# Two transposes of the closing feed-forward moved behind the first product of the sixth and seventh part

## The chip, the cores and the metric

The kernel runs on the 8 cores of one Trainium2 chip. The batch of 16 sequences (1024 rows of 256 numbers each) is split over the cores, two sequences to a core, and no core needs another. The metric is the device time in microseconds (us) of the slowest core, so a change counts when it moves that core.

## The reference

A transformer block in which each half is normalised before and after ("sandwich"):

```python
x = x + layernorm(attention(layernorm(x)))        # 16 heads of 16, causal
x = x + layernorm(ffn(layernorm(x)))
def ffn(x):                                       # 256 -> 1024 -> 256
    h = relu(x @ quantise(W1).T + b1)             # weights rounded to -1, 0, 1
    return h @ quantise(W2).T + b2
```

The layer norm takes the mean and the variance of each row of 256. All of it is in 32-bit floats.

## The kernel before

A program written by hand for each engine, with semaphores between them. Each core's work is a list of items in four segments (`opening`, `first`, `last`, `closing`); every engine walks the same list and issues, in that order, the instructions of an item that are its own. The table `PLAN` gives each item a slot; `put` appends it to the slot's list, and the slots are read one after the other. Within one slot the order is that of `PLAN`'s entries, so that an item of `ffn` stands ahead of one of `tail`. A larger number in `PLAN` therefore moves an item back on all engines that take part in it, and an engine that waits at one item issues nothing that stands behind it.

The change is in `closing`, the end, in which only the feed-forward of the last sequence is left. Its 1024 rows are four quarters q0 to q3 of 256 rows. For each quarter the hidden layer is worked in four parts of 256 hidden units, so there are sixteen parts u0 to u15 (u0 to u3 belong to q0, u4 to u7 to q1, and so on; the sixth is u5, the seventh u6). A part goes through these steps:

- TensorE (PE): first product, hidden units from the normalised rows (L1552, eight matmuls into `ring_a`)
- ScalarE (ACT), for two parts VectorE: bias and ReLU into `r` (L730, L728)
- ACT: the high half `h_hi` of `r` (L744), VectorE (DVE): the rest `h_lo` (L752)
- PE: second product, four matmuls with `h_hi` and four with `h_lo` (L1570), all parts of a quarter into the one bank `facc`
- after the quarter's last part, DVE takes `facc` away with the bias (L1316); only then may the next quarter's second product start, which PE waits for as `y2_ready`. Then follow the statistics (DVE, L1345, L1352), the reciprocal root (GpSimd, POOL, L1068 to L1074), the normalisation (ACT, L826; for the last quarter DVE, L824) and the residual (L769)

The first product reads rows that are transposed and split in a high and a low half. For q0 and q1 that is done before the closing segment's products; for q2 and q3 (the last chunk) it is done amid them: ACT normalises into `hat_y` (L826), PE transposes into a bank of `ring_d` (the item `yq`, L1481, four matmuls), ACT takes the high half `xT_hi` (L1137) and DVE the low half `xT_lo` (L1267). They are first read by the first product of u8 (q2) and of u12 (q3). The helpers that set the slots:

```python
def tail(d, first, second, o0, o1, *pieces):
    ...
    for q, at in ((2, pieces[:6]), (3, pieces[6:])):
        ...
        put(at[5], ("yq", d, q))
        put(at[5] + LO_LAG, ("lo", "yq", d, q))     # LO_LAG = 1: DVE's low half

def ffn(d, c, first, step, hhi, hlo, ffn0, ffn1, y2, out):
    for n in range(8):
        u, m = 8 * c + n, first + step * n
        put(m, ("hid0", d, u), ("hid", d, u))       # first product, ReLU
        put(m + hhi, ("hhi", d, u))
        put(m + hlo, ("hlo", d, u))
        put(m + ffn0, ("ffn", d, u, 0))
```

With `first` 12 and `step` 5.2 the first product of u5 has slot 38 and that of u6 slot 43; `hlo` of u3 has slot 36 and of u4 slot 41; DVE's taking of q0 out of `facc` has slot 42.

Of the kernel before, what the change touches and what calls it, by code (L numbers as in the profile page):

```python
# [177 lines left out]
        ("acc", -1, 1): (-7, 4),  # L178
        ("ffn", -1, 0): (12, 5.2, 3, 9, 12, 12, 15, 24),
        ("ffn", -1, 1): (51, 6.1, 5, 8, 15, 15, 15, 30),  # L180
        ("tail", -1): (14, 14, 17, 21, 20, 24, 27, 29, 32, 35, 22, 31, 32, 35, 37, 42),
    },
}

# [1417 lines left out]
```

## Time and profile before

| | us |
|---|---|
| median of 3 runs | 423.79 |
| lowest, highest run | 422.04, 423.91 |
| the profiled execution | 422.0 |
| its span on the slowest core (core 1) | 420.4 |
| spans of the eight cores | 417.0 to 420.4 |
| PE busy | 378.9 (90%) |
| DVE busy | 326.4 (78%) |
| ACT busy | 266.9 (63%) |
| POOL busy | 179.5 (43%) |

The span runs from the first to the last instruction of a core, the profiled execution's own time is 1.6 us longer. Busy time says which engine has most to do over the whole span; what the change is worth hangs on some 15 us of it, from about 380 us on, which the rows further below show one by one. "Granted clock" (PEclk) is the share of TensorE's full clock of 2.4 GHz that the profile shows for a stretch; 0.50 is the lower level, 1.2 GHz.

### The profile page before, as it was taken

The page shows a single profiled execution, that of the slowest core. Times are in us where ns is not written, and L with a number is a line of the kernel's source. Part 1 is how long each engine was busy: PE and PEld are TensorE (multiplying, and loading weights), DVE is VectorE, ACT ScalarE, POOL GpSimd, SP SyncE. Part 2 cuts the span into 40 slices and gives each one's busy share as a digit, 9 for nine tenths or more (in the row PEclk, how much of TensorE's full clock was granted, in tenths as well). Part 3 has the DMA queues.
Part 4 walks back from the last instruction along what each step waited for, and adds up shares of the span by engine and source line. Part 5 has one row for each costly group of instructions (what it writes and reads, how often), then busy time and mean ns, then how long its engine had stood idle before and what let it go on. Part 6 is the DMA issues. An engine that isn't in the chain of part 4 may idle for free.

```text
span 420.4 us, 10914 instructions; the slowest of 8 cores (417.0 to 420.4 us)
## 1 busy us (share of the span) xinstructions
PE 378.9 (90%) x2943; PEld 234.0 (56%) x2943; DVE 326.4 (78%) x705; ACT 266.9 (63%) x586; POOL 179.5 (43%) x274
## 2 busy tenths in 40 slices
PE   5687887999999999999998899999999998797991
PEld 5675634444346555543574455656667662286991
DVE  2869896899999868798878899898698755566763
ACT  0564056765976787686767786855665758648861
POOL 4791215286875724402215644114363335514242
PEclk9699999999999999999999999999999999998997
DMA  6754263022112003202320211023201000100011
GB/s 175 195 127 95 62 149 48 0 74 78 30 57 80 3 6 86 66 3 79 104 79 0 67 51 40 3 78 116 67 1 52 2 3 2 52 2 0 3 51 50
DMA packets 27826, 23.49 MB, mean 56 GB/s; under 512 B 6474, under 2 KB 27402, under 8 KB 27770
## 3 DMA queue, kind: packets, MB, share of 16 engines
q1 hardware_dynamic: 27418, 22.34, 19.6%
q0 software_dynamic: 352, 0.46, 0.5%
q8 instruction: 28, 0.46, 0.4%
q14 instruction: 28, 0.23, 0.2%
HBM read 7.74 MB, written 2.10 MB: 23 GB/s over the span
## 4 chain that ended last, share of the span: by engine, by line
PE 57%; SPq 11%; DVE 10%; issue 7%; POOL 5%; DMA 5%; ACT 3%; ACTq 0%; DVEq 0%; POOLq 0%
PE acc L1437 11%; PE ring_d L1458 11%; PE ring_a L1421 10%; SPq L862 10%; PE ring_a L1552 6%; PE facc L1570 5%; PE ring_d L1381 3%; PE ring_d L1514 3%; DVE pm L1223 2%; DVE stats L1345 2%; DMA qst<-nmT 2%; POOL rstd L1071 2%; PE facc L1458 2%; PE ring_d L1498 2%; DMA xin<-x 1%
## 5 line engine op out<-in xcount | busy, mean ns | idle before, releaser
L1130 ACT ACTIVATE probs<-ring_a 128x512 f32<-128x512 f32 (+3 forms) x384 | 167.6, 494 | 82.3 <-PE ring_a L1421 81.4
L1223 DVE TENSOR_REDUCE pm<-ring_d 128x1 f32<-128x512 f32 (+3 forms) x256 | 158.0, 655 | 21.1 <-PE ring_d L1458 20.1
L1421 PE MATMUL ring_a<-qst,kst 99*128 99x512 bf16 (+3 forms) x384 | 118.2, 327 | 7.5 <-ACT probs L1130 3.6
L1458 PE MATMUL ring_d<-kst,qst 96*128 96x512 bf16 (+4 forms) x484 | 92.1, 275 | 7.2 <-DVE pm L1223 2.5
L1057 POOL TENSOR_SCALAR_AFFINE_SELECT probs<-probs 128x512 f32<-128x512 f32 x64 | 42.4, 663 | 88.3 <-ACT probs L1130 85.0
L1437 PE MATMUL acc<-probs,v 128*17 128x512 f32 (+3 forms) x768 | 77.5, 490 | 0.1
L1458 PEld LDWEIGHTS ring_d<-kst,qst 96*128 96x128 bf16 (+1 forms) x484 | 37.1, 97 | 51.0 <-issue 39.2
L1421 PEld LDWEIGHTS ring_a<-qst,kst 99*128 99x128 bf16 x384 | 35.6, 97 | 47.7 <-issue 36.2
L1223 DVE TENSOR_REDUCE pm<-facc 128x1 f32<-128x512 f32 (+3 forms) x48 | 31.4, 654 | 2.5 <-PE facc L1458 2.3
L730 ACT ACTIVATE r<-ring_a,b_col 128x256 f32<-128x256 f32 x54 | 22.5, 468 | 16.0 <-PE ring_a L1552 15.6
L1068 POOL TENSOR_SCALAR var<-mv 128x2 f32<-128x2 f32 (+1 forms) x20 | 6.6, 332 | 60.3 <-DVE mv L1352 60.1
L752 DVE TENSOR_TENSOR h_lo<-r,h_hi 128x512 fp32r<-128x512 f32 x32 | 24.4, 764 | 5.9 <-ACT h_hi L744 5.7
L1437 PEld LDWEIGHTS acc<-probs,v 128*17 128x17 f32 x768 | 14.5, 96 | 21.7 <-issue 17.0
L1570 PE MATMUL facc<-w2T,h_lo 128*128 128x256 f32 x128 | 23.0, 302 | 1.3 <-DVE h_lo L752 1.0
L1570 PE MATMUL facc<-w2T,h_hi 128*128 128x256 f32 x128 | 22.9, 302 | 0.5 <-ACT h_hi L744 0.4
L1345 DVE BATCH_NORM_STATS2 stats<-y 128x6 f32<-128x256 f32 x48 | 17.9, 416 | 4.5 <-POOL y L765 3.0
L1400 PE MATMUL ring_a<-ident_bf 128*128 128x128 bf16 x205 | 18.8, 261 | 2.3 <-POOL ident_bf L992 2.3
L1071 POOL TENSOR_TENSOR rstd<-var,half_neg 128x2 f32<-128x2 f32 (+1 forms) x22 | 20.6, 936 | 0.0
L1570 PEld LDWEIGHTS facc<-w2T,h_lo 128*128 128x128 f32 x128 | 18.2, 191 | 3.6 <-issue 2.8
L1458 PE MATMUL facc<-kst,qst 96*128 96x128 bf16 (+4 forms) x92 | 17.9, 272 | 2.5 <-DMA qst<-qc 1.3
L1570 PEld LDWEIGHTS facc<-w2T,h_hi 128*128 128x128 f32 x128 | 18.3, 194 | 2.7 <-issue 1.8
L742 POOL CAST h_hi<-r 128x512 fp32r<-128x512 f32 x16 | 10.6, 662 | 20.9 <-ACT r L730 13.7
(176 smaller groups left out, 604.9 us busy)
## 6 DMA issues: line engine op xcount, KB each, us to landing
qst<-qc SPq DMA_DIRECT2D x93, 64.0 KB, 3.1
kst<-kc SPq DMA_DIRECT2D x92, 64.0 KB, 3.0
xin<-x SPq DMA_DIRECT2D x4, 512.0 KB, 6.3
xin<-x SPq DMA_DIRECT2D x2, 1024.0 KB, 5.6
out<-y SPq DMA_DIRECT2D x3, 512.0 KB, 3.6
y<-L_ffn_W SPq DMA_DIRECT2D x1, 1024.0 KB, 10.2
vst<-L_attn_W_qkv SPq DMA_DIRECT2D x6, 128.0 KB, 5.5
hat_y<-L_ffn_W SPq DMA_DIRECT2D x1, 512.0 KB, 11.5
```

The source lines that it names most:

```text
L752: ops.tensor_tensor(h_lo[:, u % HB, :, :], r[:, u % RB, :, :], h_hi[:, u % HB, :, :].bitcast(F32), ALU.subtract).then_inc(h_lo_done, 1)
L862: eng.dma_start(dst, src[heads, term, cols]).then_inc(done, 16)
L1057: nc.gpsimd.affine_select(out=diag, in_=diag, compare_op=ALU.is_ge, fill=0.0, base=0, pattern=[[0, GROUP], [1, P]], channel_multiplier=-1) ...
L1071: nc.gpsimd.tensor_tensor(rstd[:, e, 0:t], var[:, e, 0:t], half_neg[:, 0:t], ALU.pow).then_inc(ln_sems["rstd"][k], 1)
L1130: nc.scalar.activation(probs[seg.buffer(g, s) % PT][:, j, columns(s, off)], bank[:, off:BANK], ACT.Exp, scale=SCALE).then_inc(a_taken, 1)
L1223: nc.vector.tensor_reduce(pm[:, k0 // BANK, i, js[0]:js[-1] + 1], bank[:, 0:w * len(js)].rearrange("p (j w) -> p j w", w=w), AX_X, ALU.max ...
L1345: op = nc.vector.bn_stats(stats[:, e, i, :], src[:, t0 + i, :])
L1421: nc.tensor.matmul(bank[:, off:BANK], kst[g % 2][0:ROWS, j, P * kt:P * (kt + 1)], qst[g % 2][0:ROWS, c, j, off:BANK], start=True, stop=Tru ...
L1437: mm = nc.tensor.matmul(acc[QUAD * j:QUAD * j + HD + 1, off:BANK], v[:, kt, GROUP * (g % NG) + j, 0:HD + 1], probs[seg.buffer(g, s) % PT][ ...
L1458: mm = nc.tensor.matmul(bank[:, n * w + x0:n * w + x1], qst[g % 2][0:rows, i // CT, j, P * (i % CT):P * (i % CT + 1)], kst[g % 2][0:rows, ...
L1552: mm = nc.tensor.matmul(bank[:, QT * i:QT * (i + 1)], w1T[:, k, P * f:P * (f + 1)], a[:, k, cols], start=(n == 0 and k == 0), stop=(n == 1 ...
L1570: mm = nc.tensor.matmul(facc[:, D * t:D * (t + 1)], h[:, u % HB, i, P * t:P * (t + 1)], w2T[:, f, :], start=(f == 0 and not low and t == 0 ...
```

## The change

```diff
-        ("tail", -1): (14, 14, 17, 21, 20, 24, 27, 29, 32, 35, 22, 31, 32, 35, 37, 42),
+        ("tail", -1): (14, 14, 17, 21, 20, 24, 27, 29, 32, 38, 22, 31, 32, 35, 37, 43),
```

The two numbers are the slots of the items `yq` of q2 (35, now 38) and of q3 (42, now 43). Both now share a slot with a first product that stands ahead of them there.

On PE, in the closing segment, from the second product of u2 on (`aT_hi`, `aT_lo` are the rows of q0 and q1, `hat_y` those of q2 and then q3). Before:

```order
L1570 MATMUL facc<-w2T,h_hi 128x256 x4
L1570 MATMUL facc<-w2T,h_lo 128x256 x4
L1481 MATMUL ring_d<-ident,hat_y 128x128 x4
L1552 MATMUL ring_a<-aT_hi,w1T 128x256 x2
L1552 MATMUL ring_a<-aT_lo,w1T 128x256 x2
L1552 MATMUL ring_a<-aT_hi,w1T 128x256 x2
L1552 MATMUL ring_a<-aT_lo,w1T 128x256 x2
L1570 MATMUL facc<-w2T,h_hi 128x256 x4
L1570 MATMUL facc<-w2T,h_lo 128x256 x4
L1481 MATMUL ring_d<-ident,hat_y 128x128 x4
```

The transposes of q2 stand ahead of u5's first product, and u3's second product follows it. In the same place on PE, now:

```order
L1570 MATMUL facc<-w2T,h_hi 128x256 x4
L1570 MATMUL facc<-w2T,h_lo 128x256 x4
L1552 MATMUL ring_a<-aT_hi,w1T 128x256 x2
L1552 MATMUL ring_a<-aT_lo,w1T 128x256 x2
L1552 MATMUL ring_a<-aT_hi,w1T 128x256 x2
L1552 MATMUL ring_a<-aT_lo,w1T 128x256 x2
L1481 MATMUL ring_d<-ident,hat_y 128x128 x4
L1570 MATMUL facc<-w2T,h_hi 128x256 x4
L1570 MATMUL facc<-w2T,h_lo 128x256 x4
```

The eight matmuls of u5's first product changed places with q2's four transposes; in the same way u6's first product now stands ahead of q3's transposes and not behind them.

On ACT, in the same stretch, from the high half of u4 on (the `hat_y` row is the normalisation of q3, the `xT_hi` rows take the transposes of q2 and q3, the `r` rows are the ReLUs of u5 and u6). Before:

```order
L744 ACTIVATE h_hi<-r 128x512
L1137 ACTIVATE xT_hi<-ring_d 128x2x256
L826 ACTIVATE hat_y<-y,shift,rstd 128x256 x2
L730 ACTIVATE r<-ring_a,b_col 128x256 x2
L740 NO_OP
L744 ACTIVATE h_hi<-r 128x512
L1137 ACTIVATE xT_hi<-ring_d 128x2x256
L730 ACTIVATE r<-ring_a,b_col 128x256 x2
```

Taking q2's transposes away is the first thing behind u4's high half. In the same place on ACT, now:

```order
L744 ACTIVATE h_hi<-r 128x512
L826 ACTIVATE hat_y<-y,shift,rstd 128x256 x2
L730 ACTIVATE r<-ring_a,b_col 128x256 x2
L1137 ACTIVATE xT_hi<-ring_d 128x2x256
L740 NO_OP
L744 ACTIVATE h_hi<-r 128x512
L730 ACTIVATE r<-ring_a,b_col 128x256 x2
L1137 ACTIVATE xT_hi<-ring_d 128x2x256
```

The first `xT_hi` stands behind the normalisation of q3 and the ReLU of u5, the second behind the ReLU of u6.

DVE's order is unchanged. There the rows from the low half of u3 on, the same before and now, are:

```order
L752 TENSOR_TENSOR h_lo<-r,h_hi 128x512
L1267 TENSOR_TENSOR xT_lo<-ring_d,xT_hi 128x2x256
L752 TENSOR_TENSOR h_lo<-r,h_hi 128x512
L1316 TENSOR_TENSOR y<-facc,b_row 128x512
L1345 BN_STATS stats<-y 128x6 x2
L1350 NO_OP
L1352 BN_AGGR mv<-stats 128x2 x2
L1267 TENSOR_TENSOR xT_lo<-ring_d,xT_hi 128x2x256
```

Nothing moved here: the low half of q2's transposes stands ahead of u4's low half and of the taking of q0 out of `facc`, although its slot went from 36 to 39. POOL's and SyncE's lists are unchanged too, and no DMA is issued by the moved items.

## Rows read from the trace of the kernel before

**Rows 1.** Stages of core 1: stretch, length, busy time (x instructions), PEclk, DMA share, GB/s.
```profile
core 1: us, PE busy (x) PEld busy (x) DVE busy (x) ACT busy (x) POOL busy (x), PEclk, DMA share, GB/s
378.00:384.00 6.00, 3.76 (x28) 3.21 (x26) 4.78 (x13) 5.26 (x12) 3.65 (x9) 1.00 0.00 0
...
400.00:410.00 10.00, 9.82 (x82) 9.53 (x81) 6.47 (x12) 6.82 (x15) 4.39 (x8) 1.00 0.16 54
```

**Rows 2.** Timeline of core 1: start, us, engine, line, out<-in, count [idle before <-releaser].
```profile
381.23 0.69 DVE L752 TENSOR_TENSOR h_lo<-r,h_hi 128x512 fp32r<-128x512 f32 x1
...
382.07 0.72 PE L1570 MATMUL facc<-w2T,h_lo 128*128 128x256 f32 x4 [0.66 <-DVE h_lo L752]
...
384.65 0.97 PE L1481 MATMUL ring_d<-ident,hat_y 128*128 128x128 f32 x4 [1.86 <-ACT hat_y L826]
...
385.72 0.60 ACT L1137 ACTIVATE xT_hi<-ring_d 128x512 fp32r<-128x512 f32 x1 [0.70 <-PE ring_d L1481]
...
386.42 0.69 DVE L1267 TENSOR_TENSOR xT_lo<-ring_d,xT_hi 128x512 fp32r<-128x512 f32 x1 [1.41 <-ACT xT_hi L1137]
...
386.50 1.09 ACT L826 ACTIVATE hat_y<-y,shift,rstd 128x256 f32<-128x256 f32 x2 [0.18 <-POOL shift L1074]
...
387.03 0.68 DVE L752 TENSOR_TENSOR h_lo<-r,h_hi 128x512 fp32r<-128x512 f32 x1
...
387.49 0.83 ACT L730 ACTIVATE r<-ring_a,b_col 128x256 f32<-128x256 f32 x2
...
387.98 0.74 PE L1570 MATMUL facc<-w2T,h_lo 128*128 128x256 f32 x4
...
388.90 0.69 DVE L1316 TENSOR_TENSOR y<-facc,b_row 128x512 f32<-128x512 f32 x1 [1.19 <-PE facc L1570]
...
389.95 0.64 PE L1570 MATMUL facc<-w2T,h_hi 128*128 128x256 f32 x4
```

**Rows 3.** Chain of waits that ended last, core 1: start, us, what.
```profile
394.99 1.30 DVE h_lo L752
396.30 0.14 issue
396.43 0.71 PE facc L1570 x4
...
401.34 0.96 PE ring_a L1552 x8
402.30 0.95 PE facc L1570 x8
```

**Rows 4.** Granted clock around the wait, core 0 and core 2: columns as in Rows 1.
```profile
core 0: us, PE busy (x) PEld busy (x) DVE busy (x) ACT busy (x) POOL busy (x), PEclk, DMA share, GB/s
382.00:389.00 7.00, 6.12 (x39) 6.15 (x40) 3.99 (x11) 5.39 (x12) 1.61 (x4) 0.76 0.00 0
...
core 2: us, PE busy (x) PEld busy (x) DVE busy (x) ACT busy (x) POOL busy (x), PEclk, DMA share, GB/s
382.00:389.00 7.00, 6.23 (x52) 6.08 (x53) 4.84 (x10) 5.55 (x13) 3.00 (x8) 1.00 0.00 0
```

**Rows 5.** Timeline of core 2 in the same place: columns as in Rows 2.
```profile
382.21 0.63 PE L1481 MATMUL ring_d<-ident,hat_y 128*128 128x128 f32 x4 [1.87 <-ACT hat_y L826]
...
384.11 0.64 PE L1570 MATMUL facc<-w2T,h_lo 128*128 128x256 f32 x4
384.25 0.68 DVE L752 TENSOR_TENSOR h_lo<-r,h_hi 128x512 fp32r<-128x512 f32 x1
384.92 0.69 DVE L1316 TENSOR_TENSOR y<-facc,b_row 128x512 f32<-128x512 f32 x1
...
385.30 0.63 PE L1481 MATMUL ring_d<-ident,hat_y 128*128 128x128 f32 x4 [0.56 <-ACT hat_y L826]
...
386.72 0.63 PE L1570 MATMUL facc<-w2T,h_hi 128*128 128x256 f32 x4
```

**Rows 6.** Spans of two cores and their mean granted clock.
```profile
core 1: 420.4 us, clock 0.978
core 2: 417.0 us, clock 0.981
```

## The prediction

> **What bounds the kernel now.** I read the spans of the cores first, then the stages of the closing segment, the timeline of the slowest core around the moved transposes, the chain of waits behind them, and last the same place on a core whose clock did not fall. The reader is to see four things.
>
> First, core 1 sets the time, with 420.4 us against 417.0 on core 2 [rows 6]; the profiled execution took 422.0, which is 1.6 more than core 1's span. Second, PE is the bound of the closing segment, but not everywhere: between 400 and 410 it is busy 9.82 of 10 us, between 378 and 384 only 3.76 of 6 [rows 1]. Third, the longest idle stretch of PE there is the one that this change aims at: u2's second product ends at 382.07 + 0.72 = 382.79, and PE then stands still for 1.86 us, until ACT has normalised q2 and the transposes can start at 384.65 [rows 2]. Call that start T. Fourth, on core 1 the transposes take 0.97 us, on core 2 the same four take 0.63 [rows 2, 5]: behind the same wait the granted clock fell on core 1 and not on core 2. Over 382 to 389 us it is 0.76 on core 0 and 1.00 on core 2 [rows 4]; four of the eight cores (0, 1, 4, 5) show such a fall there, each behind the same wait.
>
> **The change part by part.** *What PE gains.* Nothing is removed or added; eight matmuls change places with four, twice. The first product of u5 needs only rows that are long there, so it moves into the idle stretch: 382.79 + 0.96 at full clock [rows 3] = 383.75. The transposes still wait for ACT until T = 384.65, so the wait shrinks from 1.86 to 0.90 us. With the clock up, transposes (0.63), u3's second product (0.95) and u6's first product (0.96) then end at 387.19 [rows 3, 5]. The transposes of q3 start 3.09 us behind those of q2 on core 2, where they wait for ACT's normalisation of q3 [rows 5]. That normalisation hangs on POOL [rows 2] and not on PE, so it stays, and they start at 387.74 and end at 388.37.
>
> *What ACT loses.* Before, ACT took q2's transposes away at 385.72, in a hole ahead of q3's normalisation at 386.50 [rows 2]. Now that item stands behind this normalisation and behind u5's ReLU. The normalisation can't go earlier, since its releaser is POOL. So the ReLU stays at 387.49, ends 0.83 later, at 388.32, and only then comes `xT_hi`: 388.32 to 388.92, a move by 2.60 us. It is free on PE's side, since u8's first product is four parts away.
>
> *What that does to DVE.* This is the term that decides. DVE's order is unchanged, and `xT_lo` of q2 stands there ahead of u4's low half and ahead of the taking of q0 out of `facc`. DVE starts `xT_lo` 0.10 us behind ACT's end (385.72 + 0.60 = 386.32, start at 386.42), u4's low half 0.61 later [rows 2], and the taking 0.67 behind that where nothing else holds it [rows 5]. Now: `xT_lo` at 389.02, the low half at 389.63, the taking at 390.30, done at 390.99. Before, it started at 388.90 [rows 2] as soon as u3's second product was done. So the edit turns a wait for PE into a wait for ACT that ends 1.40 us later.
>
> *What that does to PE.* u4's second product may not write `facc` before it is taken. PE starts about 0.15 us behind DVE's end (381.23 + 0.69 = 381.92, start at 382.07 [rows 2]), so at 391.14, where it was 389.95: 1.19 us later. In between PE has nothing to issue from 388.37 on: a new idle stretch of 2.77 us, longer than the one that was filled.
>
> *What is late behind it.* The taking of q0 also starts the chain of statistics, POOL and ACT's normalisation of q0, ahead of u7's high half and its low half, which ends this chain on DVE at 394.99 + 1.30 [rows 3]. All of it moves by the same 1.40, and so does PE's start on u7's low product, from 396.43 to 397.83 [rows 3]. From there PE is the bound to the end [rows 1], so without any fall of the clock the end moves by 1.40: 422.0 + 1.4 = 423.4.
>
> *The clock.* The trace has no gap of 2.77 us in this segment, so its cost is bounded from both sides. Lower end: no fall, 0. Upper end: the fall as it was before, but with no slack to hide in. From T to the end of u3's second product PE took 387.98 + 0.74 − 384.65 = 4.07 us on core 1 and 384.11 + 0.64 − 382.21 = 2.54 on core 2 [rows 2, 5], so a fall stretches PE's work by 1.53. Before, part was hidden by core 2's wait of 0.56 for q3 [rows 5]; the distance from T to u4's second product is 5.30 on core 1 and 4.51 on core 2, a difference of 0.79. Now the stretched work would lie behind the wait: PE reaches u7 1.19 + 1.53 = 2.72 later, and only the hole of about 0.3 that stood ahead of u7's low product (u7's high product could have been followed at once; the chain shows DVE as what was waited for [rows 3]) takes something back. That gives 2.72 − 0.32 = 2.4. A gap of 1.86 sufficed on four cores of eight, so I take the upper end for the longer one.
>
> The Trainium skill (TensorE: Matmul & The Clock Gate, section Why this matters for your kernels) says to leave no long idle gaps between bursts of matmuls, or the throughput drops in mid-kernel. By that rule the change would be judged by the gap it makes as much as by the one it fills: with a fall the sum is 2.4, without one 1.4. The trace agrees as far as it goes, with 0.76 on core 0 behind the old gap.
>
> *Sum.* 422.0 + 2.4 = 424.4 against the profiled execution. That one lies 1.8 under the median of the runs shown (423.79) and at their lower end, so I put the same 2.4 on the median: **426.2 us**.
>
> **The rivals.** *A: the gap is there, the clock stays up on the slowest core.* For it: four cores of eight did not fall before. Against it: the new gap is half as long again. Then the end moves by 1.4: 425.2.
>
> *B: the wait for ACT is taken up further behind.* For it: DVE is busy only 6.47 of 10 us behind [rows 1], and PE has a hole at u7. Against it: q0's normalisation stands ahead of u7's high half on ACT, so the hole moves along and does not fill. If it did fill and the clock stayed up, 1.40 would shrink by some 0.9: +0.5, 424.3.
>
> *C: faster.* One mechanism: the gap filled ahead of T is the one behind which the clock fell, and this fall goes away on the slowest core, while the taking of q0 is not delayed. For it: T to the end is 420.4 − 384.65 = 35.75 on core 1 and 417.0 − 382.21 = 34.79 on core 2 [rows 2, 5, 6], so the fall costs 0.96 and its end would give it back: 422.8. It decides if `xT_hi` is taken by about 387.5, so that DVE can still take q0 at 388.90 (1.40 earlier than my 388.92 for its end). Against it: ACT's order puts q3's normalisation ahead, and that starts at 386.50 on POOL's word.
>
> *D: the slowest core is one that had no fall before and has one now.* It loses both: u4's second product stood at T + 4.51 and now at T + 6.49, 1.98 later, and the fall adds up to 1.53: +3.5, 427.3. For it: four such cores. Against it: they end up to 3.4 us ahead of core 1 [rows 6].
>
> **How the numbers follow.** About 0.5%, 2.1 us here, is what a measurement can tell from no change. My forecast gets 0.55, A 0.23, B 0.08, C 0.07, D 0.07. The forecast's own range is 1.8 to 3.0, most of it beyond the bound (0.8 of it); A and B lie within. So slower is 0.55 × 0.8 + 0.07 + a little from A's upper edge, 0.54; faster by over the bound needs C and a quiet opening, with all of C 0.07; the rest, 0.39, is no change. The range goes from 423.4 (A on the profiled execution's own time) to 428.0 (D on the median, and 0.7 for the spread of the runs).
>
> **What would show it.** Right: a wait ahead of the first transposes of about 0.9 us; `xT_hi` of q2 behind u5's ReLU, at T + 3.7; the taking of q0 at T + 5.6 (before T + 4.25 on core 1, T + 2.71 on core 2); a wait of PE of some 2.7 us ahead of u4's second product, put down to DVE, behind q3's transposes; a granted clock of 0.50 behind it on most cores. From T to the end 38.1 us on a core with a fall, 37 without. Wrong: `xT_hi` ahead of q3's normalisation, a taking of q0 before T + 4.3, or a wait of PE there under 1 us.

## The result and the profile after

The changed kernel takes 425.25 us (median of 14 runs, 423.75 to 427.44); the kernel before, run beside it, takes 422.86 (14 runs, 421.47 to 425.37). The ratio is 1.0067 with a 95% interval from 1.0047 to 1.0086, so the change makes the kernel slower by 2.8 us (2.0 to 3.6); the two medians themselves differ by 2.39. The forecast was slower, by 2.4. In the experiments below four runs of 444 to 461 us, in which cores 0 to 3 ran at a lower granted clock throughout, are left out of the ratios.

The rows below are from the profile of the changed kernel. The slowest core there is core 4. First its stages, in the columns of [rows 1], and with them the six us ahead of the transposes on core 1 of the kernel before:

```profile
core 4: us, PE busy (x) PEld busy (x) DVE busy (x) ACT busy (x) POOL busy (x), PEclk, DMA share, GB/s
377.40:383.40 6.00, 4.08 (x31) 3.56 (x30) 4.81 (x13) 5.38 (x13) 3.70 (x9) 1.00 0.00 0
400.00:410.00 10.00, 9.66 (x78) 9.25 (x77) 7.34 (x17) 7.18 (x16) 3.16 (x6) 1.00 0.16 54
```
```profile
core 1: us, PE busy (x) PEld busy (x) DVE busy (x) ACT busy (x) POOL busy (x), PEclk, DMA share, GB/s
378.65:384.65 6.00, 3.11 (x24) 2.59 (x22) 4.81 (x13) 5.38 (x13) 3.70 (x9) 1.00 0.00 0
```

The stage that the change aimed at did become fuller on PE: in the six us ahead of the transposes it is busy for 4.08 us, where it was 3.11. The difference of 0.97 is about the length of u5's first product (0.96 [rows 3]). The loss is not there. The timeline of core 4, in the columns of [rows 2], shows where it is (T, the start of q2's transposes, is 383.40):

```profile
383.40 0.63 PE L1481 MATMUL ring_d<-ident,hat_y 128*128 128x128 f32 x4 [0.92 <-ACT hat_y L826]
...
385.25 1.09 ACT L826 ACTIVATE hat_y<-y,shift,rstd 128x256 f32<-128x256 f32 x2 [1.47 <-POOL shift L1074]
...
386.25 0.81 ACT L730 ACTIVATE r<-ring_a,b_col 128x256 f32<-128x256 f32 x2
...
386.49 0.63 PE L1481 MATMUL ring_d<-ident,hat_y 128*128 128x128 f32 x4 [0.56 <-ACT hat_y L826]
386.96 0.59 ACT L1137 ACTIVATE xT_hi<-ring_d 128x512 fp32r<-128x512 f32 x1
...
387.65 0.69 DVE L1267 TENSOR_TENSOR xT_lo<-ring_d,xT_hi 128x512 fp32r<-128x512 f32 x1 [3.89 <-ACT xT_hi L1137]
...
388.26 0.68 DVE L752 TENSOR_TENSOR h_lo<-r,h_hi 128x512 fp32r<-128x512 f32 x1
...
388.86 0.68 DVE L1316 TENSOR_TENSOR y<-facc,b_row 128x512 f32<-128x512 f32 x1
...
389.80 1.19 PE L1570 MATMUL facc<-w2T,h_hi 128*128 128x256 f32 x4 [2.68 <-ACT h_hi L744]
```

The wait ahead of the transposes is 0.92 us, where it was 1.86. ACT, which before took the transposes away 1.07 us behind T [rows 2], now stands idle for 1.47 us until POOL releases q3's normalisation, works u5's ReLU and takes the transposes at T + 3.56. DVE waits 3.89 us for that; the low half of u4 and the taking of q0 out of `facc` stand behind it. The taking starts at T + 5.46, and PE, which has nothing else to issue, waits 2.68 us for it. Before, the taking came at T + 4.25 on core 1 and at T + 2.71 on core 2 [rows 2, 5].

One label in the last row misleads. It puts the wait down to ACT's `h_hi`. The high half of u4, which the instruction needs, ended long before, at 383.78; what ended at that moment was u6's (at 389.81), and that one is not needed. The wait is one for several semaphores, and the true releaser, DVE's taking, ended at 388.86 + 0.68 = 389.54. An experiment below shows the same wait with the other label.

The chain of waits of core 4 passes through the new wait and then through PE:

```profile
386.34 0.72 ACT r L730 x2
...
389.81 2.03 PE facc L1570 x8
391.84 1.71 PE ring_a L1552 x8
393.55 1.71 PE facc L1570 x8
395.26 1.11 PE ring_a L1552 x8
```

Eight matmuls take 1.71 us there, against 0.95 at full clock [rows 3]: behind the wait the clock fell. The granted clock and the spans of two cores, in the columns of [rows 4, 6]:

```profile
core 2: us, PE busy (x) PEld busy (x) DVE busy (x) ACT busy (x) POOL busy (x), PEclk, DMA share, GB/s
385.00:396.00 11.00, 8.15 (x57) 7.95 (x57) 6.05 (x11) 7.20 (x18) 3.13 (x5) 0.84 0.01 2
...
core 4: us, PE busy (x) PEld busy (x) DVE busy (x) ACT busy (x) POOL busy (x), PEclk, DMA share, GB/s
385.00:396.00 11.00, 7.75 (x43) 7.37 (x43) 4.76 (x10) 6.85 (x15) 2.34 (x6) 0.69 0.01 1
```
```profile
core 2: 420.1 us, clock 0.986
...
core 4: 422.7 us, clock 0.972
```

On core 2 the clock is 0.84 over these 11 us, on core 4 it is 0.69: the low stretch there is about twice as long. From T to the end of the span core 2 takes 38.00 us and core 4 39.30.

### The profile page after: what moved, and what is told of

Same layout as the page of the kernel before. It is cut to its first block, busy times and chain, and to the rows that moved or that the text cites. A ratio compares the mean times of both kernels' runs of the same rounds, so it can differ in the third digit from the quotient of the medians.

```text
span 422.7 us, 10914 instructions; the slowest of 8 cores (419.8 to 422.7 us)
## 1 busy us (share of the span) xinstructions
PE 380.2 (90%) x2943; PEld 235.3 (56%) x2943; DVE 326.5 (77%) x705; ACT 266.4 (63%) x586; POOL 180.2 (43%) x274
## 4 chain that ended last, share of the span: by engine, by line
PE 63%; DVE 8%; SPq 8%; issue 6%; ACT 5%; POOL 4%; DMA 4%; ACTq 0%; DVEq 0%; POOLq 0%
PE acc L1437 12%; PE ring_d L1458 11%; PE ring_a L1421 11%; SPq L862 7%; PE ring_a L1552 7%; PE facc L1570 6%; PE ring_d L1381 4%; PE ring_d L1514 3%; DMA bqk_col<-L_attn_b_qkv 2%; DVE stats L1345 2%; DVE pm L1223 2%; ACT probs L1130 2%; PE facc L1458 2%; PE ring_d L1498 2%; POOL rstd L1071 1%
## 5 line engine op out<-in xcount | busy, mean ns | idle before, releaser
L1421 PEld LDWEIGHTS ring_a<-qst,kst 99*128 99x128 bf16 x384 | 35.5, 98 | 46.0 <-issue 34.5
```

Of the source, the lines that this page charges most:

```text
L1421: nc.tensor.matmul(bank[:, off:BANK], kst[g % 2][0:ROWS, j, P * kt:P * (kt + 1)], qst[g % 2][0:ROWS, c, j, off:BANK], start=True, stop=Tru ...
```

## The experiments

The theory: ACT's move delays DVE's `xT_lo`, and through DVE's queue the taking of q0 and u4's second product; PE's new wait brings a fall of the clock on top. The rivals: the order on PE costs by itself, both moves share the loss, or the clock is all of it. All times below are told from T: the transposes wait for ACT's normalisation of q2 in every kernel, so no edit moves T, but T differs from core to core and from run to run. "T to the end" is a core's span less its T; it is read on each of the eight cores of a profile.

| kernel | ratio to before, 95% interval | T to the end, mean (lowest to highest) | cores with a fall behind T |
|---|---|---|---|
| before (two profiles, 16 cores) | 1 | 35.52 (34.66 to 35.89) | 12 of 16 |
| changed (two profiles, 16 cores) | 1.0067 (1.0047 to 1.0086) | 38.37 (36.98 to 39.30) | 14 of 16 |
| q2's transposes moved alone | 1.0028 (1.0005 to 1.0051) | 37.04 (37.00 to 37.11) | 0 of 8 |
| q3's transposes moved alone | 1.0004 (0.9979 to 1.0029) | 35.70 (35.06 to 37.03) | 5 of 8 |
| changed, q2's low half later on DVE | 0.9991 (0.9970 to 1.0012) | 35.67 (35.63 to 35.73) | 0 of 8 |
| changed order on PE alone | 0.9964 (0.9944 to 0.9985) | 34.49 (34.44 to 34.56) | 0 of 8 |
| changed, gap filled with matmuls | 1.0043 (1.0021 to 1.0066) | 37.04 (36.94 to 37.19) | 0 of 8 |
| before, wait filled with matmuls | 0.9979 (0.9959 to 0.9998) | 34.77 (34.64 to 34.86) | 0 of 8 |

**One of the two numbers at a time.** First only q2's slot:

```diff
-        ("tail", -1): (14, 14, 17, 21, 20, 24, 27, 29, 32, 35, 22, 31, 32, 35, 37, 42),
+        ("tail", -1): (14, 14, 17, 21, 20, 24, 27, 29, 32, 38, 22, 31, 32, 35, 37, 42),
```

> Only the first of the two slots is changed (q2's transposes from 35 to 38; q3's stay at 42). Theory (the delay is DVE's queue: the taking of q0 out of facc stands behind xT_lo of q2, which waits for ACT's xT_hi, now behind q3's normalisation and u5's ReLU): xT_hi of q2 at T + 3.5, the taking of q0 at T + 5.5, u4's second product at T + 6.4, all as in the changed kernel (T is the start of q2's transposes). PE's one gap of 2.7 us is split in two by u6's first product, 1.3 and 1.7 us, so the clock falls on fewer cores: 1.3 to 2.4 us slower than before. Rival (what costs is that both transposes stand behind a product on PE): half of the change's loss or less, and the taking of q0 no later than T + 4.3.

Measured: slower by 1.2 us (0.2 to 2.2), a little under the 1.3 expected at least. By its time alone that is less than half of the loss, as the rival asked; but the rival's other sign, a taking of q0 by T + 4.3, is not there. On all cores `xT_hi` is taken at T + 3.56, q0 at T + 5.46, and u4 starts at T + 6.39, what the changed kernel shows to within 0.02. The timeline of its slowest core, core 1:

```profile
387.56 0.63 PE L1481 MATMUL ring_d<-ident,hat_y 128*128 128x128 f32 x4 [1.51 <-ACT hat_y L826]
...
389.94 0.68 DVE L1316 TENSOR_TENSOR y<-facc,b_row 128x512 f32<-128x512 f32 x1
...
390.87 0.72 PE L1570 MATMUL facc<-w2T,h_hi 128*128 128x256 f32 x4 [1.74 <-DVE y L1316]
```

Two things are to be seen. The wait ahead of u4 is put down to DVE's taking of q0 here, the true releaser. And the transposes and u6's first product between the two waits split the idle time in 1.51 and 1.74 us; the clock stayed at 1.00 on all eight cores. So the delay is whole with this one number, and 1.3 us of T to the end (38.37 less 37.04) are the clock's.

How the delay reaches the end, when the clock stays up, is to be read from the chain of waits of the same core:

```profile
390.02 0.61 DVE y L1316
...
395.24 0.62 ACT h_hi L744
...
396.02 1.30 DVE h_lo L752
397.33 0.14 issue
397.46 0.72 PE facc L1570 x4
```

It goes from the taking of q0 through the statistics and the normalisation to u7's high and low half, and so to u7's low product, at T + 12.98.

Then only q3's slot, 42 to 43, with q2's left at 35:

> Only the second slot is changed (q3's transposes from 42 to 43; q2's stay at 35). Theory (only q2's move reaches DVE's taking of q0): the taking of q0 at T + 2.7 to T + 4.3 as before, PE's wait of 1.86 us ahead of q2's transposes stays, the time is within 0.5 us of before, perhaps 0.3 faster where u6's first product fills the wait of 0.56 for q3. Rival (both moves share the loss): 1 us or more slower than before.

Measured: no change (0.2 us, −0.9 to 1.2), as the theory has it. On the cores without a fall q0 is taken at T + 2.71 and u4 starts at T + 3.68, earlier than before, as u6's first product fills the wait for q3's normalisation. This gain is not kept: u5's low product then waits for DVE, as core 1 shows, and T to the end is 35.1 where before had 34.7 without a fall.

```profile
383.39 0.63 PE L1481 MATMUL ring_d<-ident,hat_y 128*128 128x128 f32 x4 [1.86 <-ACT hat_y L826]
...
386.10 0.69 DVE L1316 TENSOR_TENSOR y<-facc,b_row 128x512 f32<-128x512 f32 x1
...
390.68 0.71 PE L1570 MATMUL facc<-w2T,h_lo 128*128 128x256 f32 x4 [1.00 <-DVE h_lo L752]
```

The three rows are the transposes, the taking of q0, and u5's low product with its wait of 1.00 us. The rival that both moves share the loss falls. One of the five cores with a fall, core 5, took 37.03 from T to the end: over 378 to 389 us its granted clock is 0.69, that of the other four 0.84.

**DVE's queue.** The changed kernel, with q2's low half put behind the taking of q0 on DVE:

```diff
-            put(at[5] + LO_LAG, ("lo", "yq", d, q))
+            put(at[5] + (4 if q == 2 else LO_LAG), ("lo", "yq", d, q))
```

> The changed kernel, and on DVE alone the low half of q2's transposes moved behind the taking of q0 and its statistics. PE and ACT as in the changed kernel. Theory (DVE's queue): the taking of q0 goes back to about T + 2.7, u4's second product starts at about T + 3.7 behind q3's transposes, PE's gap of 2.7 us goes, the clock falls on few cores or none: 2 to 3 us faster than the changed kernel, 0.3 to 1.0 faster than before. Rival 1 (the order on PE costs): no better than before by PE's own order, still 1 us or more slower. Rival 2 (ACT is the bound, u5's high half is what is late): the gap of PE moves to u5's second product and the time stays within 0.5 us of the changed kernel.

Measured: no slower than before (−0.4 us, −1.3 to 0.5), T to the end 2.7 us under the changed kernel's. With PE's and ACT's order as in the changed kernel the gap ahead of u4 is gone. So it is mainly through DVE's order that the change costs: of the 2.7, 1.3 is the clock's and 1.4 the delay's (37.04 less 35.67). A rest of 0.9 of delay stays, against 34.77 for the kernel before without a fall. The gain over before that I expected did not come, and the timeline of core 0 (T = 384.54) says why:

```profile
385.08 0.71 DVE L752 TENSOR_TENSOR h_lo<-r,h_hi 128x512 fp32r<-128x512 f32 x1 [0.19 <-ACT h_hi L744]
385.24 1.12 POOL L1071 TENSOR_TENSOR rstd<-var,half_neg 128x2 f32<-128x2 f32 x1
...
386.28 0.69 DVE L1316 TENSOR_TENSOR y<-facc,b_row 128x512 f32<-128x512 f32 x1 [0.49 <-PE facc L1570]
...
388.03 0.63 PE L1481 MATMUL ring_d<-ident,hat_y 128*128 128x128 f32 x4 [0.97 <-ACT hat_y L826]
...
392.37 0.71 PE L1570 MATMUL facc<-w2T,h_lo 128*128 128x256 f32 x4 [1.33 <-DVE h_lo L752]
```

The taking of q0 waits for PE alone, at T + 1.74. But u5's low half now stands on DVE behind both low halves of the transposes, and u5's low product waits 1.33 us for it: a part of the delay has moved there, as the second rival had it, only smaller. And u4's low half, which is early now, runs beside POOL's root of q3's variance. That takes 1.12 us where it mostly takes 0.71, and q3's transposes start at T + 3.49, not 3.09.

**PE's order.** The kernel before, in which PE alone walks the list in the changed order:

```diff
+            def pe_items(seg):
+                items = list(seg.items)
+                for q, u in ((2, 5), (3, 6)):
+                    if ("yq", -1, q) in items:
+                        items.remove(("yq", -1, q))
+                        items.insert(items.index(("hid", -1, u)) + 1, ("yq", -1, q))
+                return items
...
-                for item in seg.items:
+                for item in pe_items(seg):
```

> The order of before on ACT and DVE, the order of the changed kernel on PE alone (q2's transposes behind u5's first product, q3's behind u6's). Theory (PE's order is harmless, what costs is the move on ACT and through it on DVE): xT_hi of q2 at T + 0.7, the taking of q0 at T + 2.7, wait of PE ahead of q2's transposes 0.9 us, no gap behind; T to the end 34.7 on all cores: 0.3 to 1.0 us faster than before, 2 to 3 faster than the changed kernel. Rival (the transposes behind a product cost by themselves): 1 us or more slower than before.

Measured: faster than before by 1.5 us (0.6 to 2.4), more than the 0.3 to 1.0 expected, 420.72 against 422.07, and T to the end 34.5 on every core. It beats both kernels. From the timeline of its slowest core, core 2 (T = 385.89; lines of PE are 9 further down in this kernel):

```profile
385.89 0.63 PE L1490 MATMUL ring_d<-ident,hat_y 128*128 128x128 f32 x4 [0.92 <-ACT hat_y L826]
...
386.61 0.60 ACT L1137 ACTIVATE xT_hi<-ring_d 128x512 fp32r<-128x512 f32 x1 [0.35 <-PE ring_d L1490]
...
388.52 0.68 DVE L1316 TENSOR_TENSOR y<-facc,b_row 128x512 f32<-128x512 f32 x1
...
389.46 0.71 PE L1579 MATMUL facc<-w2T,h_hi 128*128 128x256 f32 x4
```

The same wait of 0.92 us ahead of the transposes as in the changed kernel, but ACT takes them at T + 0.72, in the hole ahead of q3's normalisation; q0 is taken at T + 2.63, and u4 starts at T + 3.57 with no wait behind q3's transposes. The rival that the order on PE costs falls: that part of the change gains 1.0 us of T to the end (35.52 less 34.49), 0.75 of it the fall that it prevents and 0.28 the work that moved into the wait (against 34.77 with the wait filled, below). DVE's order is the same here as in the changed kernel, so the two differ in ACT's order alone: that move of two instructions costs 3.9 us of T to the end (38.37 less 34.49).

**The clock.** First the changed kernel with its gap filled, behind q3's transposes, and then the kernel before with its wait filled, by small matmuls that nothing reads. The edit of the changed kernel is shown; in the kernel before the entry is `("fill", 24): (34,)`:

```diff
+        ("fill", 36): (43,),
...
+                    if kind == "fill":
+                        n, = key
+                        for _ in range(n):
+                            nc.tensor.matmul(acc[:, 0:P], ident_bf[:, :], ident_bf[:, :], start=True, stop=True)
```

> The changed kernel with 36 small matmuls (128 x 128, bf16, into the bank acc that nothing reads any more) behind q3's transposes, so that PE works through the gap ahead of u4's second product. The dependencies and so the delay of u4 stay. Theory (delay 1.4 and fall of the clock 1.0 on top): the taking of q0 still at T + 5.5, u4's second product at T + 6.4, no core at the lower clock between T and u8; T to the end 36.8 to 37.2 on all cores, 1.0 to 2.0 us faster than the changed kernel, 0.7 to 1.6 slower than before. Rival 1 (the loss is the clock alone): back to the time of before or faster. Rival 2 (the clock costs nothing here, all is the delay): no faster than the changed kernel.

Measured: slower than before by 1.8 us (0.9 to 2.8), a little more than the 0.7 to 1.6 expected, and T to the end 37.04, 1.3 under the changed kernel's. From the timeline and the stages of its slowest core, core 6:

```profile
388.98 2.17 PE L1401 MATMUL acc<-ident_bf 128*128 128x128 bf16 x36
...
390.89 0.68 DVE L1317 TENSOR_TENSOR y<-facc,b_row 128x512 f32<-128x512 f32 x1
...
391.83 0.70 PE L1575 MATMUL facc<-w2T,h_hi 128*128 128x256 f32 x4 [0.68 <-ACT h_hi L745]
```
```profile
386.00:396.00 10.00, 8.76 (x92) 8.42 (x91) 4.75 (x10) 6.20 (x14) 2.88 (x7) 1.00 0.01 2
```

PE is now busy for 2.17 us of the gap and the clock holds at 1.00; the taking of q0 (T + 5.46) and u4's start (T + 6.40) did not move. So neither the clock alone nor the delay alone makes the loss.

> The kernel before with 24 of the same small matmuls in PE's wait of 1.86 us ahead of q2's transposes. Nothing else differs. Theory (behind this wait the clock fell on four cores, which cost them 1.0 from T to the end): no fall on any core, T to the end 34.7 to 34.9 on all, 0.4 to 1.0 us faster than before. Rival (the clock costs nothing that reaches the end): no change.

Measured: faster than before by 0.9 us (0.1 to 1.7), T to the end 34.77, no fall on any core. Of the wait of 1.86 us 0.52 are left on its slowest core, core 4, where the 24 matmuls stand:

```profile
384.42 1.51 PE L1401 MATMUL acc<-ident_bf 128*128 128x128 bf16 x24
...
386.45 0.63 PE L1486 MATMUL ring_d<-ident,hat_y 128*128 128x128 f32 x4 [0.52 <-ACT hat_y L827]
```

Dependencies are those of before, and so is what T waits for. So this is the price of the fall itself: 0.75 us on the mean of all cores (35.52 less 34.77), 1.0 on a core that had it (35.78 less 34.77).

**Both kernels once more.** For a second set of eight cores each:

> The changed kernel once more, unchanged, for a second set of eight cores. Theory (the gap of 2.7 us ahead of u4's second product brings the fall, and its length decides how much is lost): u4's second product at T + 6.4 on every core; a lower clock behind it on at least six cores of eight; T to the end 37.0 on cores without a fall, about 38.0 where the low stretch is some 3.4 us long, about 39.1 where it is some 6.8 us long. Rival (the three cores at 39 of the first profile lost their time elsewhere): low stretches of one length and ends that don't go with them.

Measured: a single run of 425.76 us. u4 started at T + 6.4 on all cores. Six cores had a fall: three with T to the end at 38.2 and a short low stretch, three at 39.0 to 39.2 with a long one; two cores without a fall took 36.98 and 37.03. Over 380 to 400 us the granted clock of these three groups is 0.91, 0.83 and 1.00, so the ends go with the length of the low stretch. The rival falls. Over both profiles: 2 cores without, 8 with a short low stretch, 6 with a long one.

> The kernel before once more, unchanged. Theory: the wait of 1.86 us ahead of q2's transposes on every core, a fall on about half of them, T to the end 34.7 to 34.9 on cores without it and 35.6 to 35.8 with it. Rival (the fall goes with certain cores): again cores 0, 1, 4 and 5 and no others.

Measured: a single run of 423.18 us. The wait of 1.86 us stood on all cores, and all eight had the fall this time, T to the end 35.61 to 35.89. So it is not tied to cores 0, 1, 4 and 5; but "about half" was too low, with 12 of 16 over both profiles.

## Why the prediction was right, and where a term was off

- *PE's gain.* Right: 0.90 us of wait were expected ahead of the transposes, 0.92 stood there; q3's transposes were expected 3.09 us behind T and came at 3.09.
- *ACT.* `xT_hi` was expected 3.67 behind T and came at 3.56; I had let ACT finish u5's ReLU, while it starts the next instruction 0.71 behind the ReLU's start.
- *DVE, the term that decides.* The taking of q0 was expected 5.65 behind T, it came at 5.46; u4's start 6.49, it came at 6.40; PE's gap 2.77, it was 2.68. The experiment on DVE's order shows that this queue is the main path.
- *What is late behind it.* Without a fall the path is the one forecast, from the taking of q0 to u7's low product: that was expected 13.18 behind T and came at 12.98 in the kernel with q2's slot alone (before, core 1: 11.78).
- *The delay at the end.* The 1.40 were reckoned against core 1, which had a fall before. T to the end without a fall is 37.0 in three kernels (expected 37), against 34.77 before with the wait filled: the delay itself costs 2.3, and 1.3 against a core that had a fall (35.78 on the mean).
- *The clock: here a term was mis-sized.* This is the step that missed: I took the fall's upper end, which in the sum came to 2.72 − 0.32 − 1.40 = 1.0 us, and 38.1 from T to the end. On 8 of 16 cores it was 1.0 to 1.3 (38.0 to 38.3); on 6 it was 1.9 to 2.3 (39.0 to 39.3), which lies above my upper end of 1.53; the mean over 16 cores is 1.33. The bound came from the only kind of fall that the trace before had, and a longer low stretch was not among the cases. It is not proper to the new gap: core 5 of the kernel with q3's slot alone shows one behind the old wait of 1.86 us. The rule of the Trainium skill that the forecast weighed (TensorE: Matmul & The Clock Gate, section Why this matters for your kernels) is borne out in its direction: 14 of 16 cores fell behind the gap of 2.68 us. The idle gap that the page names is longer than this one and than the 1.86 us behind which 12 of 16 cores fell before, so here the measured gaps decide.
- *The sum.* Mean over cores: 38.37 − 35.52 = 2.85, which meets the 2.8 of the ratio. It is made of 2.27 of delay (37.04 less 34.77), 1.33 of clock after (38.37 less 37.04), less 0.75 of clock before (35.52 less 34.77). Told as the forecast was, against a core that had a fall, it is 1.26 of delay (37.04 less 35.78, forecast 1.4) and 1.33 of clock (forecast 1.0), and 0.26 because a quarter of the cores had no fall before. One term was too high and one too low, so that the forecast of 2.4 came so near is in part luck. It is 0.4 under the ratio's 2.8.
- *The time.* 425.25 lies under the forecast of 426.2: the three runs that I put the sum on had a median of 423.79, and over 14 runs it is 422.86.
- *The rivals.* A (no fall) is the two cores at 37.0; in neither profile is one of them the slowest core. B (taken up further behind) would have left about 0.5 of the delay; where the clock stayed up, 1.26 are left. C asked for `xT_hi` by T + 2.85 and for a taking of q0 that is not delayed; the experiment on PE's order is that case, with 0.72 and 2.63, and it is faster by 1.5, where I gave 1.0. D can't be read core by core, as the fall is not tied to certain cores; in the profile after, core 4 was the latest at T (383.40, the others 381.39 to 382.25) and had the long fall as well.

## What to carry to other kernels

An item that several engines share moves on all of them when its place in a common list moves. By this case it is worth filling an engine's wait only if the other engines' parts of the moved item don't end up behind something that waits longer; move it on the one engine that idles, and leave it where it was on the rest. Look for what stands behind the moved item on the engine that is two steps away (here DVE), even when that engine's own order is unchanged: an in-order queue passes a delay on to the next item that has nothing to do with it (here the taking of q0, from T + 2.63 to T + 5.46).

## What the runs showed of the hardware that was not expected

- Work moved into a wait of 1.86 us of PE gained 0.3 us beyond what matmuls that nothing reads did there (34.49 against 34.77); but the wait brought a fall of the clock on 12 of 16 cores, worth 1.0 us each. The matmuls that nothing reads made the kernel faster by 0.9 us. Two waits of 1.51 and 1.74 us with twelve matmuls between them brought none on eight cores.
- Behind the same gap of 2.68 us the low stretch has two lengths: the granted clock over 11 us is 0.84 on core 2 and 0.69 on core 4. Both lengths also occur behind the wait of 1.86 us (0.84 and 0.69 in the kernel with q3's slot alone). What decides between the two was not tried.
- POOL's root took 1.12 us beside DVE's subtraction and 0.71 without it, and q3's normalisation and transposes, which hang on it, came 0.4 later. The Trainium skill (SBUF — State Buffer, section SBUF: two separate sides) says that a VectorE operation with two inputs in SBUF and a GpSimd operation that reads SBUF lock each other out, one for the whole of the other's instruction. The rows agree where DVE started first: its subtraction runs from 385.08 to 385.79, the root starts at 385.24 and ends 0.41 later than alone. They do not show it the other way round: on the same core a root started 0.16 ahead of a DVE addition of two such inputs, and neither took longer than alone.

```profile
382.15 0.71 POOL L1071 TENSOR_TENSOR rstd<-var,half_neg 128x2 f32<-128x2 f32 x1
...
382.31 0.69 DVE L765 TENSOR_TENSOR y<-y,xin 128x512 f32<-128x512 f32 x1 [0.50 <-ACT y L826]
```
